# Moving the products of the mixing kernels from VectorE to GpSimd, and the sum of Wr to another place in VectorE's order

**Profiler page.** How to read it: one execution, slowest core, us unless ns; L and a number is a source line. 1 busy time by engine, 2 the same in 40 slices (tenths; PEclk the granted TensorE clock), 3 DMA queues, 4 the chain that set the end, 5 groups by cost and what they waited for, 6 DMA issues and landing times.

```text
span 154.4 us, 2064 instructions; the slowest of 8 cores (152.8 to 154.4 us)
## 1 busy us (share of the span) xinstructions
PE 146.2 (95%) x762; PEld 90.1 (58%) x762; DVE 117.8 (76%) x223; ACT 64.4 (42%) x107; POOL 11.9 (8%) x12
## 2 busy tenths in 40 slices
PE   6698999999799999999999999999999999999991
PEld 3253455665555657654764774685487596684740
DVE  1084659999999999799996599778849868978311
ACT  3257577689889737204949205003100501402000
POOL 2000003000000000000140060060023000000000
PEclk9999999999999999999999999999999999999999
DMA  4899999999968999789899290550172063030303
GB/s 81 245 288 330 323 316 328 341 333 322 335 248 246 229 345 295 200 100 307 288 239 358 80 228 0 127 149 0 34 162 81 0 145 129 0 140 0 136 0 136
DMA packets 16346, 29.49 MB, mean 191 GB/s; under 512 B 1224, under 2 KB 9552, under 8 KB 16336
## 3 DMA queue, kind: packets, MB, share of 16 engines
q1 hardware_dynamic: 16336, 29.36, 63.8%
HBM read 25.16 MB, written 4.20 MB: 190 GB/s over the span
## 4 chain that ended last, share of the span: by engine, by line
PE 75%; DVE 13%; DMA 7%; SPq 2%; ACT 1%; issue 1%; DVEq 0%
PE ps L880 15%; PE ps L1001 10%; PE ps L945 10%; PE ps L1005 9%; PE ps L949 9%; PE ps L950 9%; DMA slot<-xa 7%; PE ps L980 5%; DVE a_lo L578 3%; PE ps L931 3%; PE ps L988 2%; DVE x_lo L566 2%; DVE agg_sum L589 2%; DVE prod L583 2%; PE ps L934 1%; DVE a_lo L572 1%
## 5 line engine op out<-in xcount | busy, mean ns | idle before, releaser
L949 PE MATMUL ps<-b_hi,hg_lo 128*128 128x512 bf16 x64 | 24.8, 387 | 0.0
L950 PE MATMUL ps<-b_lo,hg_hi 128*128 128x512 bf16 x64 | 24.1, 377 | 0.0
L880 PE MATMUL ps<-a_hi,x_lo 128*128 128x512 bf16 x64 | 20.7, 389 | 0.0
L474 ACT ACTIVATE z_hi<-z 128x512 fp32r<-128x512 f32 x8 | 4.6, 623 | 38.5 <-DVE z L680 38.5
L880 PE MATMUL ps<-a_hi,x_hi 128*128 128x512 f32 x64 | 17.8, 408 | 2.6 <-ACT x_hi L413 1.5
L880 PE MATMUL ps<-a_lo,x_hi 128*128 128x512 bf16 x64 | 19.9, 378 | 0.0
L390 POOL TENSOR_TENSOR xb<-xb,bias_bc 128x1024 f32<-128x1024 f32 x4 | 9.6, 2401 | 82.9 <-DVE xb L656 82.9
L1001 PE MATMUL ps<-q_hi,z_hi 128*128 128x512 f32 x64 | 15.8, 399 | 0.0
L945 PE MATMUL ps<-b_hi,hg_hi 128*128 128x512 f32 x64 | 15.7, 398 | 0.0
L1005 PE MATMUL ps<-q_hi,z_lo 128*128 128x512 bf16 x64 | 15.1, 388 | 0.0
L880 PEld LDWEIGHTS ps<-a_hi,x_hi 128*128 128x128 f32 x64 | 11.3, 188 | 6.1 <-ACT x_hi L413 3.5
(11 more groups left out here) (129 smaller groups left out, 233.2 us busy)
## 6 DMA issues: line engine op xcount, KB each, us to landing
raw<-q SPq DMA_DIRECT2D x8, 512.0 KB, 8.6
slot<-xa SPq DMA_DIRECT2D x7, 512.0 KB, 11.0
slot<-an SPq DMA_DIRECT2D x4, 512.0 KB, 16.8
slot<-b SPq DMA_DIRECT2D x4, 512.0 KB, 18.1
raw<-an SPq DMA_DIRECT2D x4, 512.0 KB, 11.9
raw<-b SPq DMA_DIRECT2D x4, 512.0 KB, 4.8
xb<-x SPq DMA_DIRECT2D x4, 512.0 KB, 9.4
x_phases<-x_ph SPq DMA_DIRECT2D x4, 512.0 KB, 3.7
```

Of the source, the lines that this page charges most:

```text
L880: return pe.matmul(ps[:, bank, :], w, v, start=(first and part == 0), stop=(final and part == 2))
L949: pe.matmul(ps[:, X1[t][h], :], upper(hg_lo[:, c, ts]), upper(b_hi[:, c, hs]), start=False, stop=False)
L950: return pe.matmul(ps[:, X1[t][h], :], upper(hg_hi[:, c, ts]), b_lo[:, c, hs], start=False, stop=(c == JC - 1))
```

**Old kernel.**

| | before |
|---|---|
| time, median of 3 | 156.38 us |
| the profiled execution's own time | 156.17 us |
| span of the slowest core in it (8 cores: 152.8 to 154.4) | 154.4 us |
| PE busy | 146.2 us, 95% |
| DVE busy | 117.8 us, 76%, 223 instructions |
| ACT busy | 64.4 us, 42% |
| POOL busy | 11.9 us, 8%, 12 instructions |

**Computes.**

```python
# layer 0, conditional mixing: 8 kernels mixed by an attention of each batch
h = gelu(gelu(embedding @ W0 + b0) @ W1 + b1)
att = softmax(h @ W2 + b2)                        # (64, 8)
agg_w = einsum('bk,koi->boi', att, weight[..., 0])  # (64, 64, 64)
agg_b = att @ bias_k
c = einsum('boi,bih->boh', agg_w, x) + agg_b[:, :, None]
# layer 0, gated low-rank experts on c
scores = c @ Wr.T                                 # top 16 of 64, softmax -> G
h = einsum('nd,krd->nkr', c, A)
x = x + 2.0 * einsum('nkr,kdr->nd', h * G[:, :, None], B)
# layer 1: grouped convolution with 9 taps, then an int8-valued matmul
z = conv(x, weight, groups=4) + (cond @ c_weight.T)[:, :, None] + bias
x = x + (z @ (qw * sw).T + bias)
```

**Change tried.** The four `mix_terms` products move from VectorE to GpSimd: the first right behind the attention, ahead of `bias_terms`, the other three behind it; products 2 and 3 wait until VectorE's sum has read their buffer (`prod` has two). A new semaphore, `mix_terms_sb`, counts the products; `mix_step` now counts the sums alone. The sum of Wr (`rsw`) moves in VectorE's order from behind `a_rest(6)` to behind `xa_rest(4)`, ahead of the copy of the attention.

```diff
--- before.py
+++ after.py
@@ -220,6 +220,7 @@
         a0_first_sb = sem("a0_first_sb")
         a0_hi_sb, a1_hi_sb, a0_lo_sb, a1_lo_sb = sem("a0_hi_sb"), sem("a1_hi_sb"), sem("a0_lo_sb"), sem("a1_lo_sb")
         step_ps, p_ps, p_hi_sb, p_lo_sb = sem("step_ps"), sem("p_ps"), sem("p_hi_sb"), sem("p_lo_sb")
+        mix_terms_sb = sem("mix_terms_sb")
         mix_step, agg_w_sb, agg_hi_sb, agg_lo_sb = sem("mix_step"), sem("agg_w_sb"), sem("agg_hi_sb"), sem("agg_lo_sb")
         ones_r_sb, bias_hi_sb, bias_lo_sb = sem("ones_r_sb"), sem("bias_hi_sb"), sem("bias_lo_sb")
         bias_terms_sb, agg_b_ps, agg_b_sb = sem("bias_terms_sb"), sem("agg_b_ps"), sem("agg_b_sb")
@@ -389,10 +390,22 @@
                 pool.wait_ge(x1_sb, 2 * (t + 1))
                 pool.tensor_tensor(xb[:, t, :], xb[:, t, :], bias_bc[:, :], ALU.add).then_inc(x1_bias, 1)
 
+            def mix_terms(t):
+
+                kernels = mixk_sb[:, WK:WK + C * NK].rearrange("p (o k) -> p o k", k=NK)
+                if t >= 2:
+                    pool.wait_ge(mix_step, t - 1)
+                pool.tensor_tensor(prod[:, t % 2, :, :], kernels, att[:, t, :].unsqueeze(1).broadcast_to([P, C, NK]),
+                                   ALU.mult).then_inc(mix_terms_sb, 1)
+
             pool.wait_ge(mixk_in, 16)
+            pool.wait_ge(att_sb, 1)
+            mix_terms(0)
             pool.wait_ge(att_own_sb, 2)
             pool.tensor_tensor(bias_terms[:, :, :], mixk_sb[:, BIAS_K:BIAS_K + P].unsqueeze(1).broadcast_to([P, T, P]),
                                att_own[:, :].unsqueeze(2).broadcast_to([P, T, P]), ALU.mult).then_inc(bias_terms_sb, 1)
+            for t in range(1, T):
+                mix_terms(t)
             pool.wait_ge(bias_in, 32)
             for t in range(T):
                 add_bias(t)
@@ -577,17 +590,11 @@
                 dve.wait_ge(a1_hi_sb, c + 1)
                 dve.tensor_tensor(a_lo_of(c), a1_raw(c), a_hi[:, c, :].bitcast(f32), ALU.subtract).then_inc(a1_lo_sb, 1)
 
-            def mix_terms(t):
-
-                kernels = mixk_sb[:, WK:WK + C * NK].rearrange("p (o k) -> p o k", k=NK)
-                dve.tensor_tensor(prod[:, t % 2, :, :], kernels, att[:, t, :].unsqueeze(1).broadcast_to([P, C, NK]),
-                                  ALU.mult).then_inc(mix_step, 1)
-
             def mix_sum(t):
 
-                dve.wait_ge(mix_step, 2 * t + 1)
+                dve.wait_ge(mix_terms_sb, t + 1)
                 dve.tensor_reduce(agg_sum[:, t % 2, :], prod[:, t % 2, :, :], AX.X, ALU.add).then_inc(mix_step, 1)
-                dve.wait_ge(mix_step, 2 * t + 2)
+                dve.wait_ge(mix_step, t + 1)
                 dve.tensor_tensor(agg_w[:, t, :].rearrange("p (c b g) -> p c b g", b=BT, g=NG),
                                   agg_sum[:, t % 2, :].rearrange("p (c g) -> p c g", g=NG).unsqueeze(2).broadcast_to([P, CG, BT, NG]),
                                   mixk_sb[:, OWN:OWN + BT].unsqueeze(1).unsqueeze(3).broadcast_to([P, CG, BT, NG]),
@@ -716,6 +723,8 @@
                                      in1=rowvec_sb[:, OF:OF + T].unsqueeze(2).broadcast_to([NB, T, NK]),
                                      op0=ALU.mult, op1=ALU.mult).then_inc(l_of_sb, 1)
             xa_rest(4)
+            dve.wait_ge(wr_in, 16)
+            dve.tensor_reduce(rsw[:, :], wr_raw[:, :, :].rearrange("p c k -> p k c"), AX.X, ALU.add).then_inc(rsw_sb, 1)
             dve.wait_ge(att_ps, 1)
             dve.tensor_copy(att[:, :, :], ps[:, SMALL, ATT:ATT + T * NK].rearrange("p (t k) -> p t k", k=NK)).then_inc(att_sb, 1)
             dve.wait_ge(mixk_in, 16)
@@ -735,20 +744,16 @@
             dve.wait_ge(ctx_ps, 1)
             dve.tensor_tensor(ctx_own[:, :], ps[0:NB, SMALL, CTX:CTX + C], rowvec_sb[:, FSIDE:FSIDE + C], ALU.add).then_inc(ctx_sb, 1)
             xa_rest(6)
-            mix_terms(0)
             xa_rest(7)
             mix_sum(0)
-            mix_terms(1)
             a_rest(0)
             a_rest(1)
             agg_rest(0)
             mix_sum(1)
-            mix_terms(2)
             a_rest(2)
             a_rest(3)
             agg_rest(1)
             mix_sum(2)
-            mix_terms(3)
             a_rest(4)
             dve.wait_ge(bias_hi_sb, 1)
             dve.tensor_tensor(bias_lo[:, :, :], bias_terms[:, :, :], bias_hi[:, :, :].bitcast(f32), ALU.subtract).then_inc(bias_lo_sb, 1)
@@ -756,7 +761,6 @@
             a_rest(5)
             agg_rest(2)
             a_rest(6)
-            dve.tensor_reduce(rsw[:, :], wr_raw[:, :, :].rearrange("p c k -> p k c"), AX.X, ALU.add).then_inc(rsw_sb, 1)
             dve.wait_ge(s_pre_ps, 1)
             dve.tensor_reduce(s_pre[:, :, :], ps[:, SC_T, :].rearrange("p (t u k) -> p t k u", u=2, k=KX), AX.X, ALU.add).then_inc(s_pre_sb, 1)
             a_rest(7)
```

**After the run.** The kernel now needs 0.56% more time.

| | before | after |
|---|---|---|
| time, median (both timed again, in turn) | 156.0 us | 156.91 us |
| ratio to before, 95% interval | | 1.0056 (1.0041 to 1.0072) |
| span of the slowest core | 154.4 us | 155.3 us |
| PE busy | 146.2 us | 148.9 us |
| DVE busy | 117.8 us, 223 instructions | 119.8 us, 219 instructions |

A forecast was written before the change was run, and what follows sets the result against it. TensorE was taken to bound the kernel, its one reachable wait being 0.9 us for VectorE's s_pre. A new wait of about 1.1 us for bias_lo minus that 0.9 gave +0.2 us: 156.6 us, range 155.3 to 157.9.

The forecast's parts named there:

- the sum of Wr costs nothing ahead of the attention copy: On VectorE, the 0.96 us sum lands in the 3.08 us in which VectorE waits for the attention, so it costs nothing.
- the wait for s_pre closes and one of about 1.1 us for bias_lo opens: On TensorE, the 0.9 us wait ahead of the score matmuls goes; VectorE's lateness at bias_lo opens one of about 1.1 us.
- the two engines shut each other out on such operations: GpSimd and VectorE exclude each other on operations with both operands in SBUF; read from a subtraction of 1.40 us.
- The size of it, 0.9 us for each product: Each of four GpSimd products costs VectorE 0.9 us, between 0.72 seen and about 1.1; together 3.6 us.
- The sum: Up to bias_lo VectorE loses 3.6 - 2.4 = 1.2 us; new wait 1.1, minus 0.9 for s_pre, gives +0.2 us.

**Why the prediction was right in its direction and too low in its size.**

**The main cause.** The change makes the kernel 0.9 us slower because GpSimd's products and VectorE's operations with both inputs in SBUF do not run at the same time. Each of the four moved products spared VectorE 0.60 us and then held it for 1.09 to 1.10 us: 4.4 us against 2.4. VectorE took 16.98 us from the copy of the attention (21.00) to the end of bias_lo (37.98), where it had taken 15.03 (21.07 to 36.10), and TensorE waited for bias_lo 1.3 us. With the products left out and fills of the same buffers in their place, in the same order, the stalls were gone and the kernel took 154.87 us; with half of each product left out each stall fell to about 0.55 us and it took 154.79, both beside 155.92 for the kernel before.

The Trainium skill says this in "SBUF — State Buffer", section "Who interferes with whom": a VectorE instruction with two SBUF inputs contends with a GpSimd instruction that reads SBUF, not with one that only writes it, and the later of the two is held up fully. The traces agree: 1.10 us beside a product, nothing beside a fill. That it is GpSimd's reads that count, and not the multiplication that a fill leaves out with them, is what that section says; no run here separates the two.

**Step by step.**

- That the sum of Wr costs nothing ahead of the attention copy: right. It ran at 17.16 to 18.22 us with 2.78 us of idle time left behind it. Moved alone it made the kernel 0.55% faster (ratio 0.9945), the 0.9 us of the wait for s_pre.
- That the wait for s_pre closes and one of about 1.1 us for bias_lo opens: right. TensorE has no wait for s_pre after the change and one of 1.3 us for bias_lo.
- That the two engines shut each other out on such operations, which the prediction read from one lengthened subtraction: right, and shown by the run with fills (no stall) and the run with half products (0.53 to 0.55 us each).
- The size of it, 0.9 us for each product: this is the step that failed. The estimate was set between the 0.72 us seen beside `bias_terms`, GpSimd's only product in this stretch before, and a most of about 1.1 us, named without a working; each new product cost 1.09 to 1.10 us, so 4.4 us instead of 3.6. The 0.72 reads as the remainder of a stall: before the change GpSimd's product began at 23.12 us, VectorE was then in an operation that it had already begun, a small one with an input in PSUM followed, and the subtraction that was held came only at 23.71. Behind the start of each new product VectorE comes at once to an operation on two SBUF inputs. That the difference between 0.72 and 1.10 is this part was read from the rows and not tested by a run.
- The sum: up to bias_lo 4.4 - 2.4 = 2.0 us late instead of 1.2. TensorE loses that less the 0.1 us that lay between the end of bias_lo and its matmul before, so 1.9 us: 1.6 of it shows as waits, 1.3 for bias_lo and, ahead of it, 0.3 for sc_t; the other 0.3 us stands in no row of waits. The wait for sc_t, a copy that ScalarE makes from PSUM, came because ScalarE had waited 1.0 us for VectorE's agg_w; it adds nothing of its own, since bias_lo ends behind it in any case. Minus the 0.9 us of the wait for s_pre that makes +1.0, where +0.2 was forecast; from the attention matmul to the score matmuls TensorE took 20.61 us (20.55 to 41.16) instead of 19.61 (20.63 to 40.24). The measured time is 0.9 us up. The 156.6 us forecast looks nearer to the measured 156.91 than the step was, and that is luck: it stood on a time before of 156.38, and the later runs put that at 156.0.

**What the products were worth at best.** With the sum of Wr moved and the products left on VectorE the kernel took 155.09 us (0.9925 to 0.9965 of before). With the sum moved and fills in place of the products, so that neither engine makes them, it took 154.87 (0.9909 to 0.9947). The intervals overlap: once TensorE waits for nothing here, 2.4 us less on VectorE buys about 0.2 us, which isn't clear of the noise. All the gain that can be told from noise lay in the move of the sum; the move of the products had next to nothing to win, and made alone it cost 1.3% (ratio 1.0127).

**What to carry to other kernels.**

Before an elementwise operation with two SBUF inputs is moved from VectorE to GpSimd, look at what VectorE will run beside it: if that too reads two SBUF tensors, VectorE saves its own 0.60 us and loses GpSimd's 1.1. Such work belongs beside VectorE's idle time or its PSUM operations; no run here moved the products there. And look first whether a cheap move into an idle stretch already closes the wait, as 0.96 us did here: what was freed beyond that was worth about 0.2 us, within the noise, and what it costs can open a wait further up, at a consumer that had 0.1 us to spare.

**What the runs showed of the hardware.**

- The stall goes with the size of the product: about 1.10 us for 512 elements in each partition, 0.53 to 0.55 for 256. The products' own rows are 0.2 to 0.3 us longer than the stalls (1.30 to 1.40 and 0.74 to 0.85 us, where no other product runs just ahead). As an estimate from the Trainium skill's "GPSIMD Engine Reference", section "Instruction dispatch", two-input work takes about 2.5 cycles for each element, which at the 1.2 GHz that the page gives is 512 x 2.5 / 1.2 = 1.07 us. The stalls of 1.09 to 1.10 us agree with it.
- The size of the VectorE instruction did not matter: one of 32 elements, 0.19 us by itself, was held as long as a subtraction of 512.
- The two took turns. Behind `bias_terms` GpSimd had a second product ready; VectorE's subtraction came in between, so this product shows 1.73 us instead of 1.30, and the next subtraction (1.77 us) then waited for it.
- A fill of 512 elements took GpSimd 0.53 us and lengthened nothing on VectorE.
- VectorE operations with an input in PSUM were not held. The timeline of the changed kernel, first with GpSimd idle, then where GpSimd adds a bias of 1024 elements:

```profile
53.73 2.14 DVE L622 SCALAR_TENSOR_TENSOR stage<-agg_b,rs_t,ps 128x128 f32<-128x128 f32 x8
...
77.33 2.15 DVE L622 SCALAR_TENSOR_TENSOR stage<-agg_b,rs_t,ps 128x128 f32<-128x128 f32 x8
...
77.57 2.40 POOL L391 TENSOR_TENSOR xb<-xb,bias_bc 128x1024 f32<-128x1024 f32 x1 [43.06 <-DVE xb L663]
```

  The eight together take 2.15 us, beside 2.14 with GpSimd idle. No run put a GpSimd product beside a VectorE reduction, so that stays open.
